# The end of a two-layer adapter kernel: output chunks begun with identity x x1, copied by ScalarE, each in a bank of its own

**Profiler page.** How to read it: one execution, slowest core, us unless ns; L and a number is a source line. 1 busy time by engine, 2 the same in 40 slices (tenths; PEclk the granted TensorE clock), 3 DMA queues, 4 the chain that set the end, 5 groups by cost and what they waited for, 6 DMA issues and landing times.

```text
span 734.2 us, 12343 instructions
## 1 busy us (share of the span) xinstructions
PE 719.7 (98%) x4502; PEld 645.3 (88%) x4502; DVE 340.5 (46%) x887; ACT 113.8 (16%) x309; POOL 57.8 (8%) x115
## 2 busy tenths in 40 slices
PE   8999998999999999999999999999999999999996
PEld 8999997898889988898889888988889888998996
DVE  2000296056525554465426561655346543674644
ACT  2222300031102110022003200311012100320111
POOL 1222310001100010001000110001000000010100
PEclk9999999999999999999999999999999999999999
DMA  7899991506654467248714764447634782395542
GB/s 281 319 417 385 385 411 31 223 4 193 235 207 166 143 229 283 101 135 295 280 74 177 233 242 186 174 138 238 261 122 146 244 298 87 144 340 205 221 185 72
DMA packets 38705, 156.23 MB, mean 213 GB/s; under 512 B 8837, under 2 KB 11909, under 8 KB 28421
## 3 DMA queue, kind: packets, MB, share of 16 engines
q1 hardware_dynamic: 27714, 78.72, 28.2%
q0 software_dynamic: 9216, 71.31, 28.2%
q10 hardware_dynamic: 1730, 5.58, 1.9%
HBM read 133.24 MB, written 22.35 MB: 212 GB/s over the span
## 4 chain that ended last, share of the span: by engine, by line
PE 90%; DVE 4%; DMA 2%; SPq 2%; issue 1%; ACT 0%; POOLq 0%; DVEq 0%
PE base_ps L339 17%; PE base_ps L340 17%; PE base_ps L341 17%; PE base_ps L348 8%; PE out_ps L408 4%; PE low_ps L408 4%; PE mix_both L362 4%; PE mix_both L373 3%; PE out_ps L362 2%; PE low_ps L362 2%; PE out_ps L339 2%; PE out_ps L340 2%; PE out_ps L341 2%; DVE w_lo L681 1%; PE low_ps L373 1%; PE out_ps L373 1%
## 5 line engine op out<-in xcount | busy, mean ns | idle before, releaser
L339 PE MATMUL base_ps<-yT,w_hi 128*128 128x512 f32 (+1 forms) x576 | 213.6, 371 | 1.3 <-DVE xT L801 1.1
L341 PE MATMUL base_ps<-yT,w_hi 128*128 128x512 f32 (+1 forms) x576 | 211.6, 367 | 0.0
L340 PE MATMUL base_ps<-yT,w_lo 128*128 128x512 f32 (+1 forms) x576 | 211.4, 367 | 0.0
L339 PEld LDWEIGHTS base_ps<-yT,w_hi 128*128 128x128 f32 x576 | 108.4, 188 | 21.2 <-DVE xT L801 4.0
L341 PEld LDWEIGHTS base_ps<-yT,w_hi 128*128 128x128 f32 x576 | 108.4, 188 | 18.1
L340 PEld LDWEIGHTS base_ps<-yT,w_lo 128*128 128x128 f32 x576 | 108.5, 188 | 15.8
L840 DVE TENSOR_TENSOR xT<-xT,out_ps 128x512 f32<-128x512 f32 (+1 forms) x53 | 35.4, 668 | 102.8 <-PE out_ps L341 102.8
L348 PE MATMUL base_ps<-ag_raw,stage 128*128 128x136 f32 x640 | 75.2, 280 | 1.6 <-DMA stage<-in_w 1.0
L348 PEld LDWEIGHTS base_ps<-ag_raw,stage 128*128 128x128 f32 x640 | 74.4, 190 | 2.5 <-issue 1.4
L950 POOL DMA_DIRECT2D adapter<-folded x60 | 31.9, 532 | 564.7 <-PE low_ps L408 491.3
L697 DVE TENSOR_TENSOR x1T<-xT,x1T 128x256 fp32r<-128x256 f32 x120 | 45.4, 420 | 59.5 <-ACT x1T L571 59.5
(11 more groups left out here) (158 smaller groups left out, 848.0 us busy)
## 6 DMA issues: line engine op xcount, KB each, us to landing
adapter<-folded POOLq DMA_DIRECT2D x63, 1088.0 KB, 5.4
stage<-in_w SPq DMA_DIRECT2D x40, 512.0 KB, 7.6
x_rows<-in_x SPq DMA_DIRECT2D x32, 512.0 KB, 8.8
xT<-in_x_turned SPq DMA_DIRECT2D x16, 1024.0 KB, 6.0
out<-xT SPq DMA_DIRECT2D x28, 512.0 KB, 2.7
folded<-adapter ACTq DMA_DIRECT2D x10, 544.0 KB, 6.7
w_raw<-in_w SPq DMA_DIRECT2D x8, 256.0 KB, 8.1
w_raw<-in_w SPq DMA_DIRECT2D x4, 512.0 KB, 12.0
```

Of the source, the lines that this page charges most:

```text
L339: pe.matmul(dst, st_hi, mv_lo, start=start, stop=False, skip_group_check=True)
L340: pe.matmul(dst, st_lo, mv_hi, start=False, stop=False, skip_group_check=True)
L341: return pe.matmul(dst, st_hi, mv_hi, start=False, stop=stop, skip_group_check=True)
```

**Old kernel.**

| what | value |
|---|---|
| median of 3 runs | 736.33 us (735.84 to 737.25) |
| the profiled execution's own time | 735.89 us |
| its span in the profile | 734.2 us |
| mean granted TensorE clock | 0.998 of full speed |
| TensorE busy | 719.7 us (98%) |
| VectorE busy | 340.5 us (46%) |
| ScalarE busy | 113.8 us (16%) |
| chain that ended last, by engine | PE 90%, DVE 4%, DMA 2%, SPq 2%, issue 1% |

**Task.**

```python
def layer0(x):   # y = x mixed by a 64x64 matrix chosen per sample
    y = einsum('bct,bcd->bdt', x, L0_cond_weights[itok_B_0_15])
    probs = softmax(y @ W_gate.T); top 2, renormalised -> route_w
    return y @ W_base.T + b_base + einsum('bner,eor->bno', (y A) * route_w, B)
def layer1(x):   # y = x times a 1024x1024 matrix chosen per sample
    y = einsum('bsi,boi->bso', x, L1_cond_weight[itok_B_3_7])
    scores = 8 * softmax(y @ Wr.T + br)
    return 2 * einsum('bshr,hor,bsh->bso', y A, B, scores)
x = x + layer0(x)        # called x1 below
return x + layer1(x)
```

**Patch.** All of it is in the last 20 us of the kernel. In half B of the last round, `tail_low` of chunk 3 goes behind the last delta products instead of ahead of them. During the scoring, TensorE multiplies the identity (fp32) with x1 (fp32, 128x256) into the banks of the four odd output chunks. The 12 transposes of the identity become 4 ahead of `turn_tail` and 4 behind it. Each output chunk has a bank of its own. The two products of a chunk that read the high part of the turned rows come first; for chunks 0 and 1 they begin once ScalarE has written that part, and the third product waits for the low part. Even chunks are added to x1 by VectorE as before, odd chunks, whose banks already hold x1, are copied to x1's place by ScalarE. The stores of half B wait for both engines.

```diff
--- before.py
+++ after.py
@@ -37,7 +37,7 @@
 SLOTS = 3
 HALF = KC // 2
 WARM = 24
-REST = 12
+REST = 4
 
 
 
@@ -203,6 +203,7 @@
         tail_lo_done = sem("tail_lo_done")
         tail_low_done = sem("tail_low_done")
         tail_step = sem("tail_step")
+        tail_copied = sem("tail_copied")
         TAIL_STEPS = 7
         PLAN_STEPS = 14
         ROUTE_STEPS = 20
@@ -241,6 +242,11 @@
 
         tail_adapter = [adapter_more[:, :, :, :], adapter[:, 1, :, :, :], adapter[:, 2, :, :, :], adapter[:, 0, :, :, :]]
 
+        def tail_bank(n):
+
+            return (out_ps[:, A], base_ps[0][:, A], mix_ps[0][:, A], base_ps[1][:, A],
+                    mix_ps[1][:, A], base_ps[2][:, A], low_ps[:, A], base_ps[3][:, A])[n]
+
         block = ctx.enter_context(nc.Block())
 
         @block.sync
@@ -274,7 +280,11 @@
 
             def store_out(q, r, pair, toks=ALL):
                 h = half_of(r, pair // 2)
-                sp.wait_ge(final_done, at(q, r + (toks == B), KC, KC + 2 * pair + 2))
+                if toks == B:
+                    sp.wait_ge(final_done, at(q, r, KC, 2 * KC + pair + 1))
+                    sp.wait_ge(tail_copied, pair + 1)
+                else:
+                    sp.wait_ge(final_done, at(q, r, KC, KC + 2 * pair + 2))
                 two = slice(2 * (pair % 2), 2 * (pair % 2) + 2)
                 sp.dma_start(out[bass.ds(at(q, r, 4, pair), 1), :, :, toks].rearrange("a p k n -> (a p) k n"),
                              xT[:, h, two, toks]).then_inc(stored[h], 16)
@@ -519,18 +529,43 @@
                     turn_lw(0, last, range(TILES // 2))
                 for n in ((), (), (0,), (1, 2), (3, 4), (5, 6), (7,), ())[k]:
                     make_out(0, last, n, (out_ps, low_ps)[n % 2][:, A], max(n - 1, 0), A)
-                if k >= HALF:
+                if k >= HALF and k < KC - 1:
                     tail_low(k - HALF)
             delta(1, B)
 
-            for n in range(HALF, KC):
+
+            for n in range(HALF - 1, KC):
                 tail_low(n)
 
+
+            for n in range(1, KC, 2):
+                pe.matmul(tail_bank(n), identity[:, :], chunk(last, n)[:, B], start=True, stop=False,
+                          skip_group_check=True)
             for _ in range(REST):
                 pe.transpose(out_ps[:, 0:P], identity[:, :], identity[:, :])
             turn_tail()
-            for n in range(KC):
-                make_out(0, ROUNDS, n, base_ps[n % 4][:, A], max(n - 3, 0), B)
+            for _ in range(REST):
+                pe.transpose(out_ps[:, 0:P], identity[:, :], identity[:, :])
+
+            def tail_out_large(n):
+                cols = slice(n * P, (n + 1) * P)
+                pe.matmul(tail_bank(n), b1_lo[:, cols], lwT[:, 0, B], start=(n % 2 == 0), stop=False, skip_group_check=True)
+                pe.matmul(tail_bank(n), b1_hi[:, cols], lwT[:, 0, B], start=False, stop=False, skip_group_check=True)
+
+            def tail_out_small(n):
+                pe.matmul(tail_bank(n), b1_hi[:, n * P:(n + 1) * P], lwT[:, 1, B], start=False, stop=True,
+                          skip_group_check=True).then_inc(out_done, 1)
+
+
+            pe.wait_ge(lwT_hi_done, at(0, ROUNDS, 1, 1))
+            for n in range(2):
+                tail_out_large(n)
+            pe.wait_ge(lwT_lo_done, at(0, ROUNDS, 1, 1))
+            for n in range(2):
+                tail_out_small(n)
+            for n in range(2, KC):
+                tail_out_large(n)
+                tail_out_small(n)
 
         @block.scalar
         def _(act):
@@ -623,6 +658,9 @@
             act.wait_ge(tail_step, 3)
             act.activation(exp1[0:CH, :, :], below1[0:CH, :, :], ACT.Exp).then_inc(exp1_done, 1)
             lwT_high(0, ROUNDS, B)
+            for n in range(1, KC, 2):
+                act.wait_ge(out_done, at(0, ROUNDS, KC, n + 1))
+                act.copy(chunk(ROUNDS - 1, n)[:, B], tail_bank(n)).then_inc(tail_copied, 1)
 
         @block.vector
         def _(dve):
@@ -919,8 +957,8 @@
                     add_base(0, last, n + 2, B)
             tail_scoring()
             lwT_low(0, ROUNDS, B)
-            for n in range(KC):
-                final(0, last, n, base_ps[n % 4][:, A], B)
+            for n in range(0, KC, 2):
+                final(0, last, n, tail_bank(n), B)
 
         @block.gpsimd
         def _(pool):
```

**After the run.** New time over old: 0.9962, so close to no change.

The kernel after took 733.93 us (median of 8 executions, 732.68 to 735.15), the kernel before in the same rounds 736.64 us. The ratio is 0.9962, 95% interval 0.995 to 0.9975: faster by 2.8 us (1.8 to 3.7). The profiled execution took 734.74 us, its span is 733.1 us.

The account below looks back on a forecast made before the run. The prediction took a serial chain at the kernel's end as the bound, TensorE bounding its first and last part. Terms: -0.5 - 0.6 - 1.4 + 0.2 = -2.3 us, to 734.0 us, range 733.1 to 735.4.

Parts of the forecast that it names:

- The hole ahead of chunk 4's low products: Between last delta products and chunk 4's low products: moving chunk 3's low products there fills TensorE's 0.47 us wait, -0.5 us.
- The early start of two chunks' large products: Behind the turn: chunks 0 and 1's large products run while VectorE writes the low part, hiding first-product start-up, -0.6 us.
- The clock: Last 15 or so output products: filling both TensorE holes keeps the granted clock at 1.0, 15 x 0.095 = -1.4 us.
- ScalarE's copies of the odd chunks: Output chunks: ScalarE and VectorE share them, keeping up with one each 0.36 us; last step stays about 0.4 us.
- the identity products: During scoring: four fp32 products take at most 1.96 us, 2.4 with four transposes, so the turn is not held back.
- The stores: Kernel end: stores come every 0.7 us instead of 1.3, each needs nearly 0.8; the last queues by 0.1 to 0.2.

Follow-up runs that it names:

- second comparison: The kernel after, unchanged, run again beside 29 executions of the kernel before: 733.93 us, ratio 0.9971 (0.9955 to 0.9988).

**Why the prediction was right, and which of its terms were not.**

The prediction was 734.0 us (733.1 to 735.4), 2.3 us less than before: 0.5 for a hole that moved work fills, 0.6 for starting two chunks' large products early, 1.4 for the clock, 0.2 given back by denser stores. Measured were 733.93 us, 2.8 us less than before (1.8 to 3.7), and in a second comparison 2.1 us less (0.9 to 3.3). In the profiled executions the tail, from the last base chunk on, went from 19.1 to 16.7 us.

The main cause, as far as the times show one, is that TensorE waits less in the chain of the tail. It no longer waits ahead of chunk 4's low products (0.73 us of the chain), and it starts the output products without VectorE's low part (0.46 us); the stores give 0.2 us back. That part comes in every execution: where the clock was 1.000 throughout, the kernel before took 734.16 us and the kernel after 733.01, 1.15 us less. On another chip the kernel after without its filling, at a clock of 1.000, was likewise below the kernel before, 733.28 us against 734.53.

The second cause is TensorE's clock. It is the largest piece of the profiled pair, 1.4 us, but only some executions pay it. In the profiled execution of before the granted clock fell from 1.00 to 0.50, from 2.4 to 1.2 GHz, at 727.5 us, after TensorE had been idle for 1.0 us in the scoring and 0.9 us around the turn, and 15 products took 0.21 us each instead of 0.12. With the holes filled it stays at 1.00. Filling alone, in the kernel before, brought the stretch from the first output product to the last add from 4.99 to 3.60 us; taking the filling out of the kernel after brought 3.54 back to 5.03. The Trainium skill, "TensorE: Matmul & The Clock Gate", Part 1, says that activity releases a throttled clock, and gives half and full rate, 1.2 and 2.4 GHz, as its two states. The traces agree, with 1.00 and 0.50 and products of 0.12 and 0.21 us.

Point by point:

- The hole ahead of chunk 4's low products. Predicted 0.5, measured 0.73 (7.52 to 6.79 us to the scoring; with this step alone in the kernel before also 6.79). The mechanism was right, the size was off: only the idle time was counted. In the chain the first product behind the stall takes 0.28 us where those behind it take 0.06 or 0.07, and that slow start goes with the stall.
- The early start of two chunks' large products. Predicted 0.6, measured 0.46 (turn to first product, 1.38 to 0.92). The first product's start-up was booked as hidden. It is not: 0.38 us after, 0.39 before. It begins earlier by VectorE's 0.42 us cast and the handover, and lasts as long. With the output products held back until the low part was there, the first of them started 1.47 us behind the turn instead of 0.92.
- The clock. Predicted 1.4, and in the profiles 1.40 (4.99 us with the fall, against 3.59 in the kernel before with only the chunk 3 step moved, where all 24 products ran at full clock). The step that failed is that every execution of before pays it. With only the chunk 3 step moved and both holes left, the clock fell after the last product and cost nothing; with only the holes filled, the time fell by 0.3 us (up to 1.2), not 1.4. The counts of falls in the mean clocks give an estimate of 0.2 to 0.4 us. By subtraction of 1.15 from the 2.1 to 2.8 us it would be 0.95 to 1.65. These overlap only in part, so how much of the mean gain is the clock's stays open.
- ScalarE's copies of the odd chunks. Said to keep up, and no gain was booked. Right, by the trace: with VectorE alone, the stretch is 3.64 us instead of 3.54. What the identity products bring is thus mainly that they are work for TensorE: 1.94 us of it in the scoring, estimated as 1.96 at most. As estimated, they end before the rows are ready, and the scoring still takes 2.29 us. An fp32 product costs four times an fp32r one, 0.49 us against 0.12 at 256 columns. The Trainium skill, "FP8 and Floating Point Precision", TensorE Precision Notes, gives four passes for true fp32, and the trace agrees.
- The stores. Predicted 0.1 to 0.2 given back, measured about 0.2 (2.9 to 3.1 us behind the last add or copy).

The two mis-sized terms nearly cancel, +0.23 and -0.14, which is luck. The larger luck is the clock's: booked in full, it put the sum at 2.3 us, while 1.15 us and the direct 0.3 (up to 1.2) make 1.45, at most 2.35. The 1.45 lies within the interval of the second comparison (0.9 to 3.3) and below that of the first (1.8 to 3.7). So the mechanisms are shown, but the whole of the 2.8 us is not accounted for.

**To carry to other kernels.**

When a serial tail leaves TensorE idle just ahead of its last products, put work into the holes: idle transposes at 0.12 us do as well as useful work, and the twelve that stood in the kernel before were worth 1.7 us (0.4 to 2.9). Read a clock fall in one profile as a chance, not a constant: book it in part, and compare the executions with a clock of 1.000 to see what the rest of the change gives. When you remove a stall, count the slow first instruction behind it (0.2 us here) too. When you only move a start ahead, do not count it, as it comes along (0.38 us against 0.39 here).

**What was not expected of the hardware.**

The same program shows the fall at other places in other executions. In the tail it came at 727.5 us in the kernel before, at 725.7 us in the kernel after without filling, and, with the chunk 3 step alone, only when the products were done. In all three TensorE is idle for 1.00 us ahead of the turn, and behind it for 0.92, 0.46 and 0.92 us. So the second hole was the narrower one where the fall came earliest. In the first round, where all kernels are alike and TensorE waits some 2 us, the clock fell in four of nine profiles and cost about 1.2 us. That can explain much of the spread of 735.84 to 738.26 us that one kernel shows, and it made the profiled spans differ by 1.1 us where the tails differ by 2.4.
